# The last stage of a six-stage model: three experts moved behind the routed ones, sums on two engines

### What does this kernel compute?

```python
logits = x @ gate_w.T                      # 1024 x 64
scores = sigmoid(logits)
# groups of 8 experts, the best 4 groups, in them the best 8 experts
topk_w = scores at topk_idx, divided by their sum, times 2.5
# buf[e]: the first 256 tokens that chose expert e
g = einsum('ech,ehi->eci', buf, w_gate)
u = einsum('ech,ehi->eci', buf, w_up)
y = einsum('eci,eih->ech', silu(g) * u, w_down)
out[token] += y[e, place of the token] * topk_w
x = x + out
```

### What was edited?

Experts 14, 15 and 16 (LAST = 3) leave the front part and come after the 47 routed experts; their units are numbered 28 to 33. Their weights are loaded after those of the routed experts and split into parts while the last routed experts run. The results are fetched while the products of those units run. The eight results of a token are summed by VectorE for tiles 0 to 3 and by TensorE, with an identity matrix into PSUM, for tiles 4 to 7; each addition to x has a place in the plan between the units. The low parts of the gated units 0 to 27 are made on VectorE, those of 28 to 33 stay on GpSimd. The low parts of x are made in another order, and a unit waits only for its half. x is stored tile by tile.

```diff
-DENSE = 17
+DENSE, LAST = 17, 3
...
+    ADDED_BY_PE = (4, 5, 6, 7)
...
-        self.units = units = 2 * DENSE
+        self.pe_summed, self.stored = f("pe_summed"), d("stored")
+        self.units, self.early = 2 * DENSE, 2 * (DENSE - LAST)
+        units = self.early
+        self.loads = [*range(DENSE - LAST), *range(DENSE, EXPERTS), *range(DENSE - LAST, DENSE)]
+        self.load_of = {e: n for n, e in enumerate(self.loads)}
...
+            if s < LATER and s >= LATER - 3 * LAST and (LATER - s) % 3 == 0:
+                self.plan.append(("parts", DENSE - (LATER - s) // 3))
+        ups, downs = ([(kind, u) for u in range(units, self.units)] for kind in ("up", "down"))
+        adds = [("add", t) for t in range(NT)]
+        self.plan += ups[:-1] + adds[:1] + ups[-1:]
+        for n, step in enumerate(downs):
+            self.plan += [step, *adds[n + 1:n + 2]]
+        self.plan += adds[len(downs) + 1:]
...
-        for e in range(DENSE + self.NW):
-            self.load_expert(sp, on, e)
+        for n in range(DENSE - LAST + self.NW):
+            self.load_expert(sp, on, n)
...
+        on.wait_ge(self.w_low, DENSE)
+        on.wait_ge(self.l_down, LATER)
         for t in range(NT):
-            on.wait_ge(self.summed, t - 4)
+            if t >= 5:
+                on.wait_ge(self.summed, t - 4)
             sp.dma_start(self.yt(t), self.results[t * P * 8:(t + 1) * P * 8, :]
                          .rearrange("(p k) d -> p (k d)", k=8)).then_inc(*self.xs_in[t % 5].one())
+        for n, t in enumerate(s[1] for s in self.plan if s[0] == "add"):
+            on.wait_ge(self.added, n + 1)
+            on.wait_ge(self.y_out, 2 * self.units)
+            sp.dma_start(self.out.rearrange("b (q p) d -> p (b q) d", p=P)[:, t, :],
+                         self.c.x[:, t, :]).then_inc(*self.stored.one())
+        on.wait_ge(self.stored, NT)
...
-        for k, flow in enumerate((self.xt_dve, self.xt_act)):
-            for half in range(2):
+        for half in range(2):
+            for k, flow in enumerate((self.xt_dve, self.xt_act)):
...
-                if n >= 1:
+                if n > self.early:
                     self.lower(pool, on, n - 1)
...
-                if half == 0 and e + 1 < DENSE:
+                if half == 0 and e + 1 < DENSE - LAST:
                     self.weights_high(act, on, e + 1)
                 on.wait_ge(self.gate_done, u + 1)
                 on.wait_ge(self.h_done, u - 1)
                 act.activation(self.sg[:, u % 2, :], self.banks[2 * (u % 2)][:, :],
                                ACT.Silu).then_inc(*self.silu.one())
-                if u >= 1:
+                if u not in (0, self.early):
                     self.higher(act, on, u - 1)
-                if u == self.units - 1:
+                if u in (self.early - 1, self.units - 1):
                     self.higher(act, on, u)
+            elif kind == "parts":
+                self.weights_high(act, on, u)
...
+                if 0 < n < self.early:
+                    self.lower(dve, on, n - 1)
+                if n == self.early - 1:
+                    self.lower(dve, on, n)
...
+                    on.wait_ge(self.added, self.added.n)
...
+            elif kind == "parts":
+                self.weights_low(dve, on, n)
+            elif kind == "add":
+                self.add(dve, on, n)
...
-        for t in range(NT):
-            on.wait_ge(self.xs_in[t % 5], len(range(t % 5, LATER, self.NX)) + t // 5 + 1)
-            dve.tensor_reduce(self.sum[:, t % 2, :].rearrange("p (d o) -> p d o", o=1),
+    def fetched(self, on, t):
+        on.wait_ge(self.xs_in[t % 5], len(range(t % 5, LATER, self.NX)) + t // 5 + 1)
+    def add(self, dve, on, t):
+        if t in self.ADDED_BY_PE:
+            on.wait_ge(self.pe_summed, self.ADDED_BY_PE.index(t) + 1)
+            total = self.sum_bank(t)
+        else:
+            total = self.sum[:, t % 2, :]
+            self.fetched(on, t)
+            dve.tensor_reduce(total.rearrange("p (d o) -> p d o", o=1),
                               self.yt(t).rearrange("p (k d) -> p d k", k=8), AX.X,
                               ALU.add).then_inc(*self.summed.one())
             on.wait_ge(self.summed, t + 1)
-            dve.tensor_tensor(c.x[:, t, :], c.x[:, t, :], self.sum[:, t % 2, :],
-                              ALU.add).then_inc(*self.added.one())
+        on.wait_ge(self.y_out, self.y_out.n)
+        dve.tensor_tensor(self.c.x[:, t, :], self.c.x[:, t, :], total, ALU.add).then_inc(*self.added.one())
+    def sum_bank(self, t):
+        return self.banks[t % 4][:, 0:D]
...
-                on.wait_ge(self.x_low, 2 * KC)
+                on.wait_ge(self.x_low, KC * (half + 1))
                 on.wait_ge(self.w_low, e + 1)
                 on.wait_ge(self.h_done, n - 1)
+                if n >= self.early:
+                    on.wait_ge(self.l_xt, LATER)
+                    on.wait_ge(self.l_h, LATER)
...
+                if n >= self.early:
+                    on.wait_ge(self.l_y, LATER)
...
+            elif kind == "add" and n in self.ADDED_BY_PE:
+                self.fetched(on, n)
+                on.wait_ge(self.h_done, self.units)
+                for k in range(8):
+                    mm = pe.matmul(self.sum_bank(n), c.ident[:, :], self.yt(n)[:, k * D:(k + 1) * D],
+                                   start=(k == 0), stop=(k == 7))
+                mm.then_inc(*self.pe_summed.one())
...
-                on.wait_ge(self.h_done, self.units)
+                on.wait_ge(self.h_done, self.early)
...
-                on.wait_ge(self.y_out, 2 * self.units)
+                on.wait_ge(self.y_out, 2 * self.early)
...
         for i in range(first, last + 1):
-            STAGES[i](c, ins.get, scratch, load)
-        c.run(Store(c, out))
+            STAGES[i](c, ins.get, scratch, load, out)
+        if last + 1 < len(STAGES):
```

More of the change, by code:

```diff
@@ L1368, in __init__ @@
         self.sum_max, self.rnorm, self.rq_done = f("lt_sum_max"), f("lt_rnorm"), f("lt_rq_done")
-        self.k_scaled, self.fs_zero, self.f_chain = f("lt_k_scaled"), f("lt_fs_zero"), f("chain")
+        self.k_scaled, self.fs_zero, self.f_chain = f("lt_k_scaled"), f("pe_summed"), f("chain")
         self.f_var, self.f_rstd, self.f_scaled = f("lt_f_var"), f("lt_f_rstd"), f("lt_f_scaled")
@@ L2126, with __init__ @@
     CHOICE = 11
-    def __init__(self, c, g, places, results):
+    ADDED_BY_PE = (4, 5, 6, 7)
+    def __init__(self, c, g, places, results, out):
         super().__init__(c)
-        nc, self.g, self.places, self.results = c.nc, g, places, results
+        nc, self.g, self.places, self.results, self.out = c.nc, g, places, results, out
         NW = self.NW
@@ L2219, in sp @@
         for s in range(LATER - self.NX):
-            if DENSE + self.NW + s < EXPERTS:
-                self.load_expert(sp, on, DENSE + self.NW + s)
+            if DENSE - LAST + self.NW + s < EXPERTS:
+                self.load_expert(sp, on, DENSE - LAST + self.NW + s)
             self.load_places(sp, on, self.NX + s)
@@ L2234, in load_places, with slot, load_expert @@
                      .rearrange("(p j) d -> p j d", j=2)).then_inc(*self.xs_in[i].one())
[L2236 to L2240, removed]
+    def slot(self, e):
+        n = self.load_of[e]
+        return n % self.NW, n // self.NW + 1
+    def load_expert(self, sp, on, n):
+        g, e = self.g, self.loads[n]
+        i, _ = self.slot(e)
+        if n >= self.NW:
+            before = self.loads[n - self.NW]
+            if before < DENSE:
+                on.wait_ge(self.w_low, before + 1)
             else:
-                on.wait_ge(self.l_down, e - self.NW - DENSE + 1)
+                on.wait_ge(self.l_down, before - DENSE + 1)
         for j, src in enumerate(("moe_wg", "moe_wu")):
@@ L2286, in weights_high @@
     def weights_high(self, act, on, e):
-        i, ip = e % self.NW, e % self.NWP
-        on.wait_ge(self.e_in[i], 3 * (e // self.NW) + 3)
+        (i, times), ip = self.slot(e), e % self.NWP
+        on.wait_ge(self.e_in[i], 3 * times)
         on.wait_ge(self.y_full, 4 * (e - self.NWP) + 4)
@@ L2292, in weights_low @@
     def weights_low(self, dve, on, e):
-        i, ip = e % self.NW, e % self.NWP
+        (i, _), ip = self.slot(e), e % self.NWP
         on.wait_ge(self.w_high, e + 1)
@@ L2296, in weights_low, with lower @@
                           ALU.subtract).then_inc(*self.w_low.one())
-    def lower(self, pool, on, n):
+    def lower(self, engine, on, n):
         s = n % (self.AHEAD + 1)
         on.wait_ge(self.h_high, n + 1)
-        pool.tensor_tensor(self.hp[:, 1, s, :], self.hh[:, n % 2, :], self.hp[:, 0, s, :].bitcast(F32),
+        engine.tensor_tensor(self.hp[:, 1, s, :], self.hh[:, n % 2, :], self.hp[:, 0, s, :].bitcast(F32),
                            ALU.subtract).then_inc(*self.h_low.one())
@@ L2591, in pe @@
                 e = DENSE + n
-                i, bank = e % self.NW, self.banks[2 + n % 2]
```

(28 more changed lines are left out.)

### Where does the old version spend its time?

How to read it: one execution, slowest core, us unless ns; L and a number is a source line. 1 busy time by engine, 2 the same in 40 slices (tenths; PEclk the granted TensorE clock), 3 DMA queues, 4 the chain that set the end, 5 groups by cost and what they waited for, 6 DMA issues and landing times. The chain is left out here.

```text
span 4664.2 us, 82126 instructions
## 1 busy us (share of the span) xinstructions
PE 4155.7 (89%) x30120; PEld 2811.1 (60%) x30120; DVE 3116.0 (67%) x7290; ACT 2798.4 (60%) x5661; POOL 1805.0 (39%) x1876
## 2 busy tenths in 40 slices
PE   5899999988969999999999999957999999974895
PEld 3555555545736777777777777744555555543784
DVE  5677777767757666666666666535777777757655
ACT  2666666666837676676676676723666666652421
POOL 2322222204546555455455555413322222201843
PEclk8999999999989999999999999978999999996998
DMA  6655555525020001010010101016655555512255
GB/s 145 131 109 98 110 105 110 96 42 203 1 77 24 17 27 44 7 55 17 29 42 17 45 17 37 5 49 138 123 105 107 105 108 103 99 23 67 83 162 186
DMA packets 207469, 357.45 MB, mean 77 GB/s; under 512 B 26504, under 2 KB 116747, under 8 KB 203480
## 3 DMA queue, kind: packets, MB, share of 16 engines
q1 hardware_dynamic: 199488, 341.82, 32.4%
q0 software_dynamic: 7584, 10.39, 0.6%
HBM read 257.48 MB, written 114.98 MB: 80 GB/s over the span
## 5 line engine op out<-in xcount | busy, mean ns | idle before, releaser
L707 DVE TENSOR_REDUCE xa_m_part<-xa_ring 128x1 f32<-128x512 f32 x2048 | 1319.3, 686 | 497.6 <-PE xa_ring L856 482.6
L633 ACT ACTIVATE xa_ex<-xa_sc 128x1024 f32<-128x1024 f32 x1024 | 991.6, 1022 | 114.3 <-PE xa_sc L844 98.8
L856 PE MATMUL xa_ring<-xa_ks,xa_q_base 48*128 48x512 f32 x2048 | 519.5, 498 | 181.1 <-DVE xa_m_part L707 132.0
L1036 ACT ACTIVATE lt_p<-lt_bank,lt_stat,lt_rq 128x128 f32<-128x128 f32 (+1 forms) x768 | 365.0, 479 | 344.8 <-DVE lt_stat L1006 338.9
L1023 POOL TENSOR_SCALAR lt_p<-lt_p,lt_stat 128x192 f32<-128x192 f32 x384 | 345.8, 901 | 542.9 <-DVE lt_stat L1013 540.2
L870 PE MATMUL xa_pv<-xa_ex,xa_vs 128*17 128x256 f32 x8192 | 548.8, 386 | 0.0
L856 PEld LDWEIGHTS xa_ring<-xa_ks,xa_q_base 48*128 48x128 f32 x2048 | 201.5, 185 | 512.4 <-DVE xa_m_part L707 433.7
L844 PE MATMUL xa_sc<-xa_q_base,xa_ks 50*128 50x256 f32 x4096 | 423.3, 302 | 24.5 <-ACT xa_k L605 4.4
L844 PEld LDWEIGHTS xa_sc<-xa_q_base,xa_ks 50*128 50x128 f32 x4096 | 347.1, 187 | 115.2 <-ACT xa_vs L620 24.6
L1768 PE MATMUL lt_bank<-lt_wqk,lt_xt 128*128 128x512 f32 x768 | 365.6, 599 | 2.0 <-ACT lt_xt L1562 1.1
L555 POOL CAST xa_kp<-xa_k 128x512 fp32r<-128x512 f32 (+1 forms) x144 | 84.4, 586 | 655.7 <-ACT xa_k L613 314.9
(11 more groups left out here) (305 smaller groups left out, 8386.7 us busy)
## 6 DMA issues: line engine op xcount, KB each, us to landing
xa_ks<-keys SPq DMA_DIRECT2D x384, 256.0 KB, 9.3
keys<-xa_kp SPq DMA_DIRECT2D x128, 512.0 KB, 3.8
xa_cx<-in_ctx_t SPq DMA_DIRECT2D x64, 512.0 KB, 4.8
lt_wqk<-in_lt_wqkv SPq DMA_DIRECT2D x6, 2048.0 KB, 9.5
places<-in_moe_blank SPq DMA_DIRECT2D x47, 258.0 KB, 9.7
moe_xs<-places SPq DMA_DIRECT2D x47, 258.0 KB, 3.2
lt_w<-in_lt_w SPq DMA_DIRECT2D x6, 1536.0 KB, 7.5
xa_q_base<-xa_m_rows SPq DMA_DIRECT2D x512, 2.0 KB
```

The costliest lines, as they stand in the source:

```text
L633: act.activation(x.ex[:, n % x.NE, :, :], x.sc[n % 2][:, :, :], ACT.Exp).then_inc(*x.ex_done.one())
L707: dve.tensor_reduce(x.m_part[:, i % 2, qt, h, ch:ch + 1], x.bank(n + odd), AX.X, ALU.max).then_inc(*x.dve_out.one())
L856: pe.matmul(x.bank(n + odd), x.q_base[rows, pair, b * S + qt * P:b * S + (qt + 1) * P], x.ks[unit % x.NU][rows, pair % 4, ch * 512:(ch + 1 ...
L1036: act.activation(self.p[:, n % 5, to], s[:, at], ACT.Exp, bias=t3[:, 1, q:q + 1], scale=st.scale_of(b, h, slice(q, q + 1)) if st.scale is ...
```

### How long did it take before?

| what | us |
| --- | --- |
| profiled execution, its own time | 4666.11 |
| its span | 4664.2 |
| first product of the first expert begins | 4278.63 |
| last product of the first experts ends | about 4463 |
| last gate and up product of the 47 experts begins | 4611.9 |
| first results are in SBUF, sums begin | 4627.3 |
| store of x issued | 4659.4 |

### Did it help?

Run time stayed within half a per cent, down by 0.39%.

The changed kernel takes 4660.66 us, the median of six runs (4655.24 to 4665.26), beside 4677.23 us of the kernel before (4672.91 to 4684.38). The ratio is 0.9961, 95% interval 0.9949 to 0.9973: 18 us faster, between 13 and 24. Run again on another occasion it gave 4655.67 us and 0.9960 (0.9948 to 0.9973).

What follows compares the result with a forecast made beforehand. The prediction took GpSimd to set the front part's pace, 5.5 us a unit, against 4.2 us where TensorE is full. Its terms, -25 -11 -1 +5 +1 = -31 us, gave 4645 us, range 4631 to 4659.

Steps and rivals of the forecast that it cites:

- the first mechanism: Front part of the last stage: six units at full pace, 4.2 us each, leave it, 25 us less.
- The term for the low parts: Front part: low parts leave GpSimd for VectorE, 4.8 us a unit over some 17 units, 11 us less.
- the end: Behind the routed experts: the six units return there, and the tail grows by 4 - 4 + 1 + 4 = 5 us.
- low parts of x in a new order: Low parts of x made earlier, about 1 us less.
- Splitting weights among the routed experts: Splitting of weights while the routed experts run, costing 1 us more.
- The first sum: At the end: gate and up products of six units take 16 us, so VectorE begins the sums 4 us later.
- 4 us less work for VectorE: At the end: four sums, four additions from PSUM and 24 accumulations, 28 us instead of 32.
- a falling clock: At the end: if TensorE's clock falls, its last products and two sums become the end, 4 us more.
- The store: At the end: all stores wait for the last accumulation, eight issued where one was, 1 us more.
- The strongest way to slower: Six units at half clock behind the end, VectorE no faster with low parts than GpSimd: 4686 us; slower given 3%.

### Why was the prediction right, and the step in it that was wrong?

The prediction was 31 us faster, from 4675.74 to 4645 us, range 4631 to 4659. The kernel was 18 us faster by the ratio (0.9961, 0.9949 to 0.9973), which from 4675.74 us makes 4657.5 us, inside the range near its end; the median beside it, 4660.66 us, belongs to 4677.23 us for the kernel before. The direction and the first mechanism, units moved to where TensorE stood still, were right. The term for the low parts, 11 us, came to nothing, nearly the whole miss of 13 us. The range held in part by luck: the end was costed 4 us too long, which made up for some of it.

The main cause of the gain: six units of the first experts, 4.2 us each, left a stretch where TensorE sets the pace and went to the end, where it had stood still while results were fetched. The time of products in front of the routed experts fell from 122.9 to 97.8 us, 25.1 us as forecast, and the end behind the last routed expert grew by only 0.8 us (48.8 to 49.6 us). With the low parts left on GpSimd, so that this shift, the new sums and the stores by tile are all of the change that counts, the kernel was 0.9937 and 0.9950 of the time before in two sets of runs, at least as fast as the full change. The three weren't tried one by one.

The step that failed: "It takes the low part from GpSimd; ... I expect 4.8 us a unit over some 17 units, 11 us less." (The sum itself is rough: 0.7 us by 17 units is 12 us.) The move gained nothing: from the stage's first matmul to the first turn of a routed row it took 173.0 and 169.4 us with the full change, and 172.9 and 169.9 us with the low parts put back on GpSimd alone. GpSimd did set the pace, in so far as TensorE waited for its low parts, and these waits (15.0 us for matmuls) did go. VectorE had the room: without the row moves TensorE was busy for 99.76 of 100 us with VectorE at 91.27. In place of the old wait TensorE's matmuls came singly in three stretches, 13.2 us of gaps for no wait that the profile shows. They appear when GpSimd, rid of the low parts, issues 16 or more row moves without a break:

- with an idle subtraction between the moves the gaps were 0.5 us instead of 13.2 us, same transfers, same VectorE;
- with the low parts back on GpSimd no matmul had such a gap;
- with the low parts alone moved, on the kernel before, they were there, 13.9 us, and the kernel took 0.9997 (0.9982 to 1.0012) of the time before: this part is worth nothing by itself.

A second bound stood close behind: the end of the row moves. With the idle subtractions the last move ended 166.3 us behind the stage's first matmul; TensorE, through with its products at 163.5 us, waited 6.9 us, and the first turn of a routed row came 4.1 us behind the last move. With the change the last move ended at 156.0 us. With the same 4.1 us behind it (an estimate) the first turn could come at 160 us at the earliest, where the forecast's terms put it at 158 us. I had counted the pace of the units and not the end of the moves.

What isn't shown is how GpSimd's runs hold TensorE up. I took it that instructions reach TensorE too slowly; the trace speaks against that. Before the first gap (4362 us) the others already learned late that TensorE's products were done: ScalarE, idle, began 0.7 us late on the gate product of 4351.4 us and 15.4 us late on that of 4391.5 us, where in the kernel before it was 0.04 us in every case. Such lags are in each of the three traces with gaps, 9.6 to 15.4 us at the largest, and in none of the five without (at most 0.3 us). The few transfers of instructions, of whichever engine, give no support either: they took 0.3 to 1.4 us with the change and before alike, and full pace came back near 4407 us with none between 4396 and 4424 us. So what comes late first is the end of TensorE's products or the report of it. Which of the two, why GpSimd's issues delay it, whether it is their unbroken run or their pace, and whether the recording has a part in it stay open.

The small terms: low parts of x in a new order, forecast 1 us, gave 0.2 us up to the first down product, no more than scatter, as this part took 46.0 to 51.2 us in all eight executions. Splitting weights among the routed experts, forecast 1 us more, came to 2.4 us with all that goes on there (152.9 to 155.3 us); waits for rows were 7.2 instead of 6.1 us of it. TensorE's time beyond its products in front grew from 22.8 to 26.4 us. It did so with the low parts on GpSimd too (27.0 and 26.1 us), so it isn't theirs, and the forecast had no term for it.

The end was forecast 5 us longer and is 0.8 us longer. The first sum began 15.1 us behind the last routed down product instead of 11.9 us, 3 us later (forecast 4). From there to the last addition took 32.4 instead of 31.8 us. The forecast had 4 us less work for VectorE there and 4 us more for a falling clock; together they came to nearly nothing, as forecast, but not by the clock, which stayed at 0.89 to 1.00, at or near TensorE's upper level (2.4 GHz):

```profile
4640.00:4650.00 10.00, 9.93 (x49) 8.49 (x48) 9.72 (x12) 0.00 (x0) 0.00 (x0) 0.89 0.37 127
4650.00:4661.00 11.00, 8.26 (x44) 7.08 (x42) 5.32 (x13) 0.00 (x0) 0.00 (x0) 1.00 0.29 97
```

VectorE is full to 4650 us (third number, 9.72 of 10), and the very last addition waits 2.87 us for the sums on TensorE, two of them behind each other. The store, forecast 1 us longer, is 3 us shorter: from the last addition to the end 2.1 instead of 5.1 us, as seven of eight tiles are on their way by then.

The strongest way to slower, half clock at the end and no room on VectorE, came about in neither half.

The sum of the measured parts: -25.1 for the units, +3.6 for TensorE's other time in front, -0.2, +2.4 and +0.8 give -18.5 us, the 18.4 us of the traces and the 18 us of the timed runs. Without the failed step the forecast would have been -20 us.

### What carries over to other kernels?

Work that needs TensorE and no result of the last transfers is well placed behind them: 25 us of products cost 0.8 us there. When an engine is unloaded, ask what it does with the time: here it issued its transfers without a break, and TensorE lost nearly as much (13.2 us) as it had waited before (15.0 us). Try the parts of a change one by one, since here one was worth nothing. Where an engine has gaps that no wait explains, see too how late the others start behind its work: here that showed the trouble 10 us before the gaps and spoke against the first explanation. A saving ahead of a join counts only up to the next arrival, so cost the end of the transfers as well as the pace of the engines: here the rows were ready no earlier than about 160 us (an estimate), whatever TensorE gained in front.

### What did the runs show of the hardware?

Long runs of indirect DMA issues on GpSimd, one in about 1.3 us and 16 or more in a row, went with gaps of 0.2 to 1.6 us between TensorE's matmuls, three times in each of three executions of two kernels, and, but for a single gap of 0.5 us, not in the five executions that had subtractions between the issues or no issues at all. In the same three ScalarE, idle, began up to 15.4, 9.6 and 15.3 us behind the end of the gate product that it waited for, and in the five others never more than 0.3 us, nearly always 0.04 us.

VectorE's subtraction for the low parts of weights (128 x 768) took 1358 ns in the kernel before, 1432 and 1435 ns with the low parts back on GpSimd, 1235 ns with the idle subtraction there, but 950 ns with the change and 951 ns without row moves. In these runs it is slower when GpSimd works on SBUF data itself, and not when GpSimd only issues transfers. The Trainium skill, page "GPSIMD Engine Reference", section "1. Specifications", says that GpSimd's SBUF interfaces are shared with VectorE, with contention for VectorE's instructions with two SBUF inputs; this one has two, and the trace agrees, by 0.3 to 0.5 us an instruction.

The same code ahead of the last stage took 4267.2 to 4282.9 us in eight executions, so a change of 10 us in one stage is better read from that stage than from the span of one profile.
